# Slot rows and token rows numbered by partition, and the expert output's bias after the third gelu, in the last stage of a two-layer adaLN network

## The edit

Within `slot_rows`, slot `p * 9 + n` of an expert now stands at partition p, column n of the loaded tile (before: slot `n * 120 + p`). The rows of `token_rows` get new numbers: the token of tile t in partition p has row `p * 32 + t` of its choice (before: `t * 128 + p`). The two fills of these buffers at the start write in the new order too. The bias pass of the block before is issued behind the third gelu of a block (`LAG2 - 1` is 2), not behind the fourth.

```diff
-            slot_view = slot_rows.rearrange("(n p) c -> p n c", p=ST)
-            token_view = token_rows.rearrange("(n p) c -> p n c", p=P)
+            slot_view = slot_rows.rearrange("(e p n) c -> p e n c", p=ST, n=SB1 * JT)
+            token_view = token_rows.rearrange("(k p n) c -> p k n c", k=2, p=P)
             sp.wait_ge(M["filled_sb"], 2)
-            sp.dma_start(slot_view, far_row[0:ST, :].unsqueeze(1).broadcast_to([ST, ROWS1 // ST, RW])).then_inc(M["filled"], 16)
-            sp.dma_start(token_view, zero_row[:, :].unsqueeze(1).broadcast_to([P, 2 * T // P, P])).then_inc(M["filled"], 16)
+            sp.dma_start(slot_rows.rearrange("(p n) c -> p n c", p=ST), far_row[0:ST, :].unsqueeze(1).broadcast_to([ST, ROWS1 // ST, RW]))\
+                .then_inc(M["filled"], 16)
+            sp.dma_start(token_rows.rearrange("(p n) c -> p n c", p=P), zero_row[:, :].unsqueeze(1).broadcast_to([P, 2 * TILES, P]))\
+                .then_inc(M["filled"], 16)
...
-                             slot_view[:, e * SB1 * JT:(e + 1) * SB1 * JT, :]).then_inc(x_loaded[e % 2], 16)
+                             slot_view[:, e, :, :]).then_inc(x_loaded[e % 2], 16)
...
-                    n = k * TILES + it * KT
-                    sp.dma_start(dst.rearrange("p (n c) -> p n c", c=P), token_view[:, n:n + KT, :]).then_inc(y_loaded[it], 16)
+                    sp.dma_start(dst.rearrange("p (n c) -> p n c", c=P), token_view[:, k, it * KT:(it + 1) * KT, :]).then_inc(y_loaded[it], 16)
...
-            pool.iota(g_token, [[P, TILES]], base=0, channel_multiplier=1,
+            pool.iota(g_token, [[1, TILES]], base=0, channel_multiplier=TILES,
...
-            pool.iota(x_slot[0:ST, :], [[ST, SB1 * JT]], base=0, channel_multiplier=1,
+            pool.iota(x_slot[0:ST, :], [[1, SB1 * JT]], base=0, channel_multiplier=SB1 * JT,
...
-                    if c == C1 - 1 and blk:
+                    if c == LAG2 - 1 and blk:
                         bias_out(blk - 1)
```

## The computation

```python
gates = softmax(xf @ Wg.T)                       # T = 4096 tokens, 8 experts
topw, topi = top_k(gates, 2)
C = int(round(2 * T * 1.05 / 8))                 # 1075
pos = ...                                        # rank of the token among its expert's, in order (choice, token)
buf = zeros((8, C + 1, 128)).at[e_ord, pos].add(xf[tok_ord])[:, :C]
h = gelu(einsum('ecd,edh->ech', buf, W1) + b1[:, None, :])
y = einsum('ech,ehd->ecd', h, W2) + b2[:, None, :]
out[t] = sum over the token's two choices of weight * y[expert, pos]
x = x + gb * out
```

## The kernel as it stood

| of the profiled execution | |
|---|---|
| its own time | 1789.28 us |
| its span | 1787.5 us |
| PE, DVE, ACT, POOL busy | 1444.5, 1064.6, 946.7, 338.5 us |
| 1640 to 1680 us (inside the expert stage) | PE 36.52, ACT 17.27, POOL 18.83 us busy of 40, granted clock 1.00 |
| 1760 to 1788 us (the end) | DVE 16.07 us busy of 28, DMA share 0.85 |
| one block of the expert stage, from the chain of waits | 1617.23 to 1623.43 us |
| GpSimd's indirect transfers to `token_rows` (L621) | 72, 998 ns mean |
| slot loads (8 of 556.9 KB), to landing | 5.3 us median |
| token loads (16 of 256.0 KB), to landing | 5.2 us median |

### Its profile

How to read it: one execution, slowest core, us unless ns; L and a number is a source line. 1 busy time by engine, 2 the same in 40 slices (tenths; PEclk the granted TensorE clock), 3 DMA queues, 4 the chain that set the end, 5 groups by cost and what they waited for, 6 DMA issues and landing times.

```text
span 1787.5 us, 24562 instructions
## 1 busy us (share of the span) xinstructions
PE 1444.5 (81%) x7306; PEld 621.8 (35%) x7306; DVE 1064.6 (60%) x2606; ACT 946.7 (53%) x1253; POOL 338.5 (19%) x463
## 2 busy tenths in 40 slices
PE   4656499999989989999999998999999871009992
PEld 2434355555556651222222222222222150005551
DVE  2443466665433328999999998999999066002224
ACT  1233176676644430677777776777777830004441
POOL 3001110010054430000000000000000051754442
PEclk9878599999989995899999999999999975559996
DMA  9400000000013332000000000000000000122215
GB/s 286 120 0 1 0 1 1 1 1 1 1 36 86 85 92 55 1 19 19 19 19 19 19 19 21 19 19 19 19 1 1 24 24 3 53 55 52 57 36 157
DMA packets 71680, 65.24 MB, mean 36 GB/s; under 512 B 8192, under 2 KB 62521, under 8 KB 71175
## 3 DMA queue, kind: packets, MB, share of 16 engines
q1 hardware_dynamic: 67207, 56.27, 11.7%
q0 software_dynamic: 4352, 7.50, 1.4%
HBM read 32.81 MB, written 32.19 MB: 36 GB/s over the span
## 4 chain that ended last, share of the span: by engine, by line
PE 45%; DVE 27%; issue 15%; POOL 6%; ACT 4%; DMA 1%; DVEq 1%; SPq 0%; POOLq 0%; ACTq 0%
DVE m L1668 21%; PE banks L1001 6%; PE banks L1160 5%; PE banks L1069 4%; PE banks L1118 4%; PE banks L1298 3%; POOL slot_rows L613 3%; PE banks L872 3%; PE banks L873 3%; PE banks L874 3%; PE banks L1306 2%; PE banks L866 2%; ACT shared L767 2%; PE banks L1024 2%; PE banks L1147 1%
## 5 line engine op out<-in xcount | busy, mean ns | idle before, releaser
L1668 DVE TENSOR_REDUCE m<-banks 128x1 f32<-128x512 f32 x1024 | 634.5, 684 | 63.1 <-PE banks L1118 62.5
L782 ACT ACTIVATE shared<-banks 128x1024 f32<-128x1024 f32 x512 | 495.3, 1023 | 123.3 <-PE banks L1147 123.3
L1118 PE MATMUL banks<-shared 48*128 48x512 bf16 x1024 | 348.1, 404 | 26.4 <-DMA shared<-k_parts 8.6
L1147 PE MATMUL banks<-shared 51*128 51x512 bf16 x1024 | 261.0, 385 | 25.0 <-ACT shared L767 17.5
L1160 PE MATMUL banks<-shared,v_unit 128*9 128x512 f32 x2048 | 269.3, 598 | 0.9 <-ACT shared L782 0.5
L1118 PEld LDWEIGHTS banks<-shared 48*128 48x128 bf16 x1024 | 84.2, 94 | 429.0 <-DVE m L1668 401.9
L854 ACT ACTIVATE shared<-banks,ffn_b 128x360 f32<-128x360 f32 x96 | 53.8, 560 | 203.6 <-PE banks L1298 203.5
L1001 PE MATMUL banks<-shared,moe_w 128*128 128x512 f32 x288 | 146.7, 592 | 0.0
L1552 DVE TENSOR_TENSOR shared<-shared,banks 128x512 f32<-128x512 f32 x128 | 88.0, 687 | 93.0 <-ACT shared L713 82.1
L704 ACT ACTIVATE shared<-banks 128x512 f32<-128x512 f32 x144 | 85.8, 596 | 88.9 <-PE banks L874 88.9
L866 PE MATMUL banks<-ident,shared 128*128 128x128 f32 x288 | 53.3, 327 | 71.4 <-DVE shared L1355 62.2
(11 more groups left out here) (249 smaller groups left out, 2035.7 us busy)
## 6 DMA issues: line engine op xcount, KB each, us to landing
q_parts<-shared SPq DMA_DIRECT2D x48, 128.0 KB, 2.3
k_parts<-shared SPq DMA_DIRECT2D x48, 128.0 KB, 2.3
shared<-q_parts SPq DMA_DIRECT2D x64, 96.0 KB, 2.6
shared<-k_parts SPq DMA_DIRECT2D x64, 96.0 KB, 2.7
slot_rows<-far_row SPq DMA_DIRECT2D x1, 4455.0 KB, 36.3
shared<-slot_rows SPq DMA_DIRECT2D x8, 556.9 KB, 5.3
token_rows<-zero_row SPq DMA_DIRECT2D x1, 4096.0 KB, 47.2
shared<-token_rows SPq DMA_DIRECT2D x16, 256.0 KB, 5.2
```

Source lines behind the costliest of these rows:

```text
L782: act.activation(PB[:, (s % 4) * 2 * BLK:(s % 4 + 1) * 2 * BLK], bank(pair_of_banks, 2), ACT.Exp, scale=SCALE1).then_inc(M["d_read"], 1)
L1118: pe.matmul(bank(MAXBANKS[which]), QS[rows, q0:q0 + P], KS[rows, k0:k0 + BLK], start=True, stop=True)\
L1147: last = pe.matmul(bank(first + hh), KS[rows, k0:k0 + P], QM[rows, q0:q0 + BLK], start=True, stop=True)
L1668: dve.tensor_reduce(m_2[:, col:col + 1], bank(MAXBANKS[which]), AX_X, ALU.max).then_inc(M["d_maxread"], 1)
```

## Timing with the edit

Faster: a run takes 0.93% less time than it did.

The changed kernel takes 1773.97 us (median of 4 runs, 1770.47 to 1778.76), the kernel before 1791.36 us (median of 4, 1788.57 to 1792.59). The ratio is 0.9907, 95% interval 0.9888 to 0.9927: 17.4 us by the medians, 13 to 20 us by the interval.

What follows compares the result with a forecast made beforehand. TensorE was taken to bound the expert stage; 1790.6 us less 11.5 for bias-pass waits, 1.4 for the first slot load and 1.0 for the first token loads gave 1776.7 us. Predicted: 1777 us, 1773 to 1782 in 8 of 10 cases.

Steps and rivals of the forecast that it cites:

- The feared way to a slower kernel: Expert stage: stores to far-apart token rows take 2.2 us each, blocks 6.6 us, kernel about 1800 us; slower 0.03.

## Review

### Why the prediction was right, and where a term was off

The forecast was 1777 us, 1773 to 1782, faster; measured 1773.97 us. The main cause of the gain is the place of the bias pass: with that one line moved alone the kernel took 1774.43 us, 16.7 us less than the 1791.1 us of the kernel before on the same chip, and with the renumbering alone 1790.37 us, a ratio of 0.9999 (0.9990 to 1.0008). Each block of the expert stage fell from 6.20 to 5.49 us, as TensorE no longer waits for that pass. The cause of the gain was forecast rightly; that the number came out so close is in part luck, as two terms were off in opposite directions.

- *TensorE bounds the expert stage and idles in each block only where its transposes out wait for ScalarE's bias pass, issued behind the fourth gelu.* Right. Of 24 such waits, 12.1 us, one of 0.7 us was left, and from 1640 to 1680 us TensorE was busy for all 40.00 us, where it had been for 36.52.
- *The bias pass, 0.55 us, fits between the third and the fourth gelu, where ScalarE idles 0.65 us.* Right. It ends 0.04 us before the fourth gelu starts, and that gelu starts 0.20 us after the start of the down product behind its up product, with and without the move.
- *23 waits go, at 0.50 us each, 11.5 us.* This is the term that was mis-sized: it was 0.71 us each, 16.4 us from the first transpose to GpSimd's last transfer when the pass alone was moved (156.84 to 140.46 us). A block fell from 6.20 to 5.49 us. The forecast took the recorded wait for the whole loss. But a pair of matmuls is recorded as 0.77 us and a following pair starts 0.61 us after it when nothing is waited for, so 0.16 us of each stall lay hidden in the record ahead of it, and 0.06 us more in the transposes, which run closer together with the products around them when the stream is not broken. By the Trainium skill, "Perfetto Trace Analysis", section "Tensor Engine Instruction (MATMUL, LD_WEIGHTS)", the end that the profiler reports for such an instruction is an estimate and not an observation; the start times here fit that, since the next pair begins 0.16 us ahead of the recorded end. The Trainium skill, "TensorE: Matmul & The Clock Gate", section "Step-by-step: what each phase is for", says that the drain of one matmul overlaps the filling of the next, so that matmuls in a row follow each other in less than the time of one alone; steps of 0.61 us beside records of 0.77 us agree. How much of the 0.16 us is the record's estimate and how much the overlap, no run here shows.
- *GpSimd, with three transfers of 1 us in a block, keeps pace with blocks of 5.7 us.* Right, at 5.49 us too: its transfers stayed at 998 ns, they landed after 2.3 us (median; 2.4 before), and it idles 1.9 us in a block. The feared way to a slower kernel, by slower stores to token rows that lie far apart, did not come about.
- *The renumbering takes a quarter off the first load of slots and off the first pair of token loads, 1.4 and 1.0 us, and behind that pair VectorE's additions set the pace.* Wrong in size and in what follows. From the issue of the first load of slots to the first transpose it was 5.03 us in the mean of the five traces with slots by partition (one of them, at 4.72 us, of the changed kernel with its token loads issued later) and 5.43 us in that of the three without: 0.4 us gained. The first pair of token loads gained 0.3 us (3.70 against 4.02). Cutting the packets of a load to a ninth or a quarter did not take a quarter off the time to its landing. And the gains were not kept: VectorE waited 0.45 to 1.46 us for the second pair, whose last load landed only 6.26 to 7.13 us after the first issue (6.09 to 6.66 with the old token rows). With the old rows that wait was 0 to 0.52 us. So the time from the first token load to the last addition's end was 21.3 us in the mean with the new token rows and 20.9 us without. At the start of the stage the granted clock rose later in every trace with a renumbering, 0.50 to 0.76 of full speed from 4.5 to 6 us after the first transpose where it had been 0.99 to 1.00 (0.50 is 1.2 GHz, 1.00 is 2.4 GHz), and the time from that transpose to the last transfer to `token_rows` was 0.4 to 1.3 us longer than with the old numbering and the same place of the bias pass. Whether the renumbering causes the late clock isn't shown, as two traces of the same kernel differ by 0.7 us there.
- *The sum, 1790.6 - 11.5 - 1.4 - 1.0 = 1776.7 us.* The two errors partly cancelled: 4.9 us too little for the bias pass, 2.4 us too much for the renumbering. From the median of 4 runs before, 1791.4 - 16.4 is 1775.0 us; the last 1.0 us lies within what two medians of this kernel differ by (1773.97 and 1772.07).

### What to carry to other kernels

Where the bound engine waits behind a pass that another engine could have done earlier, look at that engine's order: a slot between two passes that both wait for the bound engine can be free, as the 0.65 us between the third and the fourth gelu was here. Size a stall of TensorE by the period of the loop, or from start to start with and without the wait, and not by the recorded idle time: here the idle time was 0.50 us and the loss 0.71. Longer runs of memory in a load are worth only what the first wait behind it loses, and the next wait can take it back: with 13824 of 71680 packets saved and nothing else changed, the time was the same to within 0.1%.

### What had not been expected of the hardware

With pieces of 2048 bytes in place of 512 SyncE issued the 16 token loads in 8.6 to 8.9 us in place of 12.3 to 12.7 us, yet the landing of one load, counted from its issue, went from 5.2 to 6.0 us in the changed kernel, and the second pair came later, by an amount that differs from run to run. The traces show which load was late. The second pair was complete with the fourth load, issued 1.65 us after the first in the changed kernel and landed 7.13 us after it, while the fifth, issued at 2.03 us, had landed at 6.29:

```profile
shared<-token_rows SPq DMA_DIRECT2D x1, 256.0 KB, 4.3
```

That is the fifth load alone, issued at 1754.70 us. The fourth landed behind the fifth in three of the four traces with the new token rows and unchanged issues, and in none of the three with the old token rows. The Trainium skill, "DMA: Bandwidth & Descriptors", section "Queues, rings and completion order", says that transfers of one issuer need not complete in the order of their issue; these landings agree.

When each pair was issued only after the pair two before it had landed, the fifth load was issued at 3.79 us after the first and the fourth landed at 5.72 us, earlier than in any of the four traces without that hold (6.26 to 7.13), and VectorE's wait for the second pair was gone. So loads issued behind it delayed the fourth, as far as this one trace shows; why it falls behind the fifth in some executions and not in others stays open.

In the changed kernel GpSimd's last transfer to `slot_rows` began at 1597.0 us in one trace and at 1601.3 us in another, so a single profiled span says little about a change of a few microseconds; times from one event to another inside the stage agreed much better.
